# Three of seven first-layer chunks in three fp32r passes instead of one fp32 matmul

## The chip, the cores and the metric

The kernel runs on one core of a Trainium2 chip. The metric is the device time of one execution in microseconds (us), the median of three runs. One further execution was profiled, and all rows shown here come from that one.

## What is computed

39 embedding rows of 16 numbers are gathered for each of 512 samples; three layers of products of fields (a compressed interaction network) follow, and then a small dense network:

```python
def _cin_layer(X0, Xi, W, b):
    Wr = W.reshape(H, F0_, Fi)
    return jnp.einsum('hjk,bjd,bkd->bhd', Wr, X0, Xi) + b[None, :, None]
X0 = embedded_features              # (512, 39, 16)
Xi, res = X0, []
for W, b in Ws:                     # three layers, H = 128
    Xi = _cin_layer(X0, Xi, W, b)
    res.append(Xi.sum(axis=2))
z = jnp.concatenate(res, axis=1)
h = jnp.concatenate([z, dense_ctx], axis=1)
h = jnp.maximum(h @ W_top1 + b_top1, 0.0)
h = jnp.maximum(h @ W_top2 + b_top2, 0.0)
return h @ W_top3
```

## The kernel before

The 512 samples go through in 16 groups of 32 samples; a group is 512 columns (32 samples times 16 numbers), four tiles of 128. Each engine runs its own program, and an order made from a table of numbers (`FIRST`, `MIDDLE`, `LAST`) sets in which order its steps stand in a *body*, the work around one group. There are 16 bodies, 0 to 15. Body 0 has the order of `FIRST`; bodies 2 to 11 are a loop. Engines meet only at semaphores.

A body does this for its own group g, and prepares later groups beside it:

- **L0 to L39 (TensorE, `slot`).** The second layer: 40 slots, ten for each tile, of three matmuls each with 512 columns (384 in the last slot of a tile). x1 and the weights are split into a high and a low part of the type fp32r, and a slot is high times high, high times low, low times high (lines 482 to 484), into one of seven PSUM banks. A slot can start when ScalarE or VectorE has emptied its bank.
- **A, V (ScalarE, L625) and V, D (VectorE, L727 and L718).** They empty the banks: ScalarE scales 4 x 128 columns by an embedding number; VectorE adds the scaled bank to a sum (V), or multiplies and adds itself (D). The sums of a tile run one behind the other on VectorE.
- **R0 to R3 (GpSimd, `sum_up`, L803, L807, L812).** When VectorE is through with a tile, GpSimd folds its sum and adds the bias. R3 of a group stands at the start of the next body, ahead of that body's gathers.
- **O0 to O3 (TensorE, L490)** use what R0 to R3 made, and ScalarE copies the result out (L611).
- **M0 to M6 (TensorE, `first_layer`, L469).** The first layer of the next group, g + 1: seven chunks, each one fp32 matmul of 117 rows by 512 columns, summed in one PSUM bank. They stand between the slots. Their products of two fields (P0 to P6, `pairs`, L684) were made a body earlier by GpSimd, in place in the buffer `xb`; those of group 1 are made in body 0 (Q0 to Q6), those of group 0 by VectorE before body 0.
- **X (ScalarE L605, VectorE L690)** splits the result of M0 to M6 in two parts, for the slots of the next body.
- **G0 to G9 (GpSimd, `gather`, L785 and L789)** start the indirect loads of the rows of group g + 3. Bodies 13 to 15 have none.
- **E (TensorE, L457)** is four small transposes, once in a body.

In the middle order TensorE has M2 behind slot 10, M4 behind slot 19 and M6 behind slot 28. GpSimd has R3, G0 to G6, R0, G7 to G9, P0, P1, R1, P2 to P5, R2, P6. GpSimd, like the other engines, takes its steps strictly in this order, and so does TensorE.

Of the kernel before, what the change touches and what calls it, by code (L numbers as in the profile page):

```python
# [5 lines left out]
F32 = mybir.dt.float32  # L6
F32R = mybir.dt.float32r
I32 = mybir.dt.int32
ALU = mybir.AluOpType
# [9 lines left out]
P = 128  # L19
# [6 lines left out]
GC = GB * D  # L26
# [9 lines left out]
PP = NF * NSH  # L36
XROWS = 2 * NF - 20
XBASE = [17 - NSH * c for c in range(NCH - 1)] + [0]
SHIFTS = [[19 - base - r for r in range(NSH)] for base in XBASE]  # L39


# [9 lines left out]
def fields_of(k):  # L51
# [9 lines left out]
O_ACT = 1.3  # L61
MIDDLE = dict(m=[1.4 + 4.6 * c for c in range(NCH)], x1=(29.6, 30.6), o=[21, 30, 40, 50], e=24.5,
              n=[4.5, 14.5, 24.5, 34.5], g=[3 + 1.5 * i for i in range(QF)], p=[20 + 2.2 * c for c in range(NCH)],
              q=[], r=[12.5, 22.5, 32.5, 42.5], kinds=KINDS)
FIRST = dict(MIDDLE, m=[9 + 3.2 * c for c in range(NCH)], q=[0.1 * c for c in range(NCH)],
             g=[13, 15, 17, 19, 23, 25, 27, 29, 33, 34], p=[35 + 0.5 * c for c in range(NCH)])
LAST = dict(MIDDLE, o=[21, 30, 38, 50], kinds=KINDS_LAST)


# [17 lines left out]
def act_order(at):  # L87
    steps = [(t * NS + k, (at["kinds"][t][k], t, k)) for t in range(TG) for k in range(NS)
             if at["kinds"][t][k] != "D"]
    steps += [(at["e"] + 0.5, ("E", 0, 0)), (at["x1"][0], ("X", 0, 0))]  # L90
    return steps + [(s + O_ACT, ("O", t, 0)) for t, s in enumerate(at["o"])]


def pool_order(at):
    return [(x, (kind.upper(), i, 0)) for kind in "gpqr" for i, x in enumerate(at[kind])]


def in_bodies(order):
# [18 lines left out]
def there(g):  # L117

    return not isinstance(g, int) or 0 <= g < NG
# [58 lines left out]
    return count(g, SCALED, len(kinds) - kinds.count("D"))  # L178


def count(g, per_group, within):

    return g * per_group + within
# [7 lines left out]
def build(nc, table, ids, first_row, ident_in, w0a, w0b, w1, w2, b0, b1, b2,  # L191
          wt1, wt1c, bt1, wt2, bt2, wt3, ctx_t, xt, out):
    es = ExitStack()
    with es:
        def sb(name, shape, dt=F32):
            return es.enter_context(nc.sbuf_tensor(name, shape, dt))
# [9 lines left out]
        w0s = sb("w0s", [P, NCH, H])  # L206

        outer = sb("outer", [P, NJ, B])
        outer_flat = outer[:, :, :].rearrange("p j b -> p (j b)")
# [20 lines left out]
        z0 = sb("z0", [P, B])  # L230
        bias = sb("bias", [P, 16])
        b1r = sb("b1r", [P, H])
        h1 = sb("h1", [P, 4, B])

        y = [pb(f"y{i}")[:, :] for i in range(YB)]
        ps_x1 = pb("ps_x1")
# [13 lines left out]
        s_embt = [sem("s_embt0"), sem("s_embt1")]  # L250
        s_prod = sem("s_prod")
        s_prod_first = sem("s_prod_first")
        s_l0 = sem("s_l0")
        s_x1hi = sem("s_x1hi")
        s_x1 = sem("s_x1")
# [50 lines left out]
        h1_sb = [h1[:, m, :] for m in range(4)]  # L306
        h2_sb = [xa[:, m, :] for m in range(2)]


# [113 lines left out]
        def _(pe):  # L423
# [37 lines left out]
            def first_layer(g, par, c):  # L461
                if isinstance(g, int) and g == 0:
                    pe.wait_ge(s_prod_first, c + 1)
                else:
                    pe.wait_ge(s_prod, count(g, NCH, c + 1 - NCH))
                    if c == 0:

                        pe.wait_ge(s_x1, count(g, 2, 0))
                nc.tensor.matmul(ps_x1[:, :], w0s[0:PP, c, :], xb[0:PP, par, c, :], start=(c == 0),  # L469
                                 stop=(c == NCH - 1)).then_inc(s_l0, 1)  # L470

# [118 lines left out]
        def _(act):  # L590
# [96 lines left out]
        def _(dve):  # L687
# [90 lines left out]
        def _(pool):  # L778
# [131 lines left out]
```

## Time and profile before

| | us |
|---|---|
| median of 3 runs | 669.97 (668.79 to 670.13) |
| the profiled execution | 666.01 |
| its span, first to last instruction | 664.1 |
| TensorE busy in the span | 633.3 |
| VectorE busy | 547.1 |
| ScalarE busy | 483.7 |
| GpSimd busy | 404.6 |

The time outside the span is 1.9 us. TensorE matmuls are pipelined, so that busy times of neighbours overlap. A body takes 35.6 us once the kernel runs evenly; the times of one body recur in the next, 35.60 us later. The start lasts until about 40 us, and the last layer and the dense network take the stretch from about 610 us on.

### The profile page before, as it was taken

The page shows a single profiled execution, that of the slowest core. Times are in us where ns is not written, and L with a number is a line of the kernel's source. Part 1 is how long each engine was busy: PE and PEld are TensorE (multiplying, and loading weights), DVE is VectorE, ACT ScalarE, POOL GpSimd, SP SyncE. Part 2 cuts the span into 40 slices and gives each one's busy share as a digit, 9 for nine tenths or more (in the row PEclk, how much of TensorE's full clock was granted, in tenths as well). Part 3 has the DMA queues.
Part 4 walks back from the last instruction along what each step waited for, and adds up shares of the span by engine and source line. Part 5 has one row for each costly group of instructions (what it writes and reads, how often), then busy time and mean ns, then how long its engine had stood idle before and what let it go on. Part 6 is the DMA issues. An engine that isn't in the chain of part 4 may idle for free.

```text
span 664.1 us, 11748 instructions
## 1 busy us (share of the span) xinstructions
PE 633.3 (95%) x2502; PEld 457.1 (69%) x2502; DVE 547.1 (82%) x1357; ACT 483.7 (73%) x1695; POOL 404.6 (61%) x490
## 2 busy tenths in 40 slices
PE   0589999999999999999999999999999999999998
PEld 0257767777777777777777777777777777766563
DVE  2468888988898989898989889888989898888741
ACT  0347868787878778787878787877778787986742
POOL 5778877776858494858576776858492531122420
PEclk9999999999999999999999999999999999999999
DMA  7464242314140404031221314140404000600000
GB/s 214 110 168 103 59 117 46 93 15 125 14 124 9 127 7 128 7 100 36 66 71 42 95 18 119 14 123 9 129 7 130 2 5 0 239 5 1 0 1 0
DMA packets 66834, 44.52 MB, mean 67 GB/s; under 512 B 47457, under 2 KB 50401, under 8 KB 66546
## 3 DMA queue, kind: packets, MB, share of 16 engines
q1 hardware_dynamic: 61682, 42.85, 22.3%
q0 software_dynamic: 5120, 1.32, 2.9%
q8 instruction: 11, 0.18, 0.1%
q14 instruction: 21, 0.17, 0.1%
HBM read 40.89 MB, written 1.94 MB: 64 GB/s over the span
## 4 chain that ended last, share of the span: by engine, by line
PE 84%; POOL 7%; DVE 3%; issue 3%; DMA 2%; SPq 1%; ACT 0%; DVEq 0%; POOLq 0%
PE y L482 20%; PE y L483 19%; PE y L484 19%; PE ps_x L469 12%; PE y L490 5%; POOL rows L789 4%; POOL xb L684 2%; PE y L558 2%; PE y L537 2%; DVE acc L718 2%; DVE acc L727 1%; PE y L579 1%; PE y L569 1%; PE y L567 1%; PE y L568 1%
## 5 line engine op out<-in xcount | busy, mean ns | idle before, releaser
L625 ACT ACTIVATE y<-y,embs 128x128 f32<-128x128 f32 x1286 | 351.7, 354 | 69.8 <-PE y L484 68.2
L482 PE MATMUL y<-w_hi,x_hi 128*128 128x512 f32 (+1 forms) x640 | 301.6, 471 | 2.7 <-issue 1.6
L718 DVE SCALAR_TENSOR_TENSOR acc<-y,embs,acc 128x128 f32<-128x128 f32 x954 | 270.2, 345 | 15.8 <-PE y L484 0.5
L727 DVE TENSOR_TENSOR acc<-y,acc 128x512 f32<-128x512 f32 x322 | 222.0, 690 | 48.2 <-ACT y L625 32.8
L483 PE MATMUL y<-w_lo,x_hi 128*128 128x512 f32 (+1 forms) x640 | 247.6, 387 | 0.0
L484 PE MATMUL y<-w_hi,x_lo 128*128 128x512 f32 (+1 forms) x640 | 246.5, 385 | 0.0
L789 POOL DMA_INDIRECT rows<-in_table,idx x160 | 153.6, 960 | 55.7 <-issue 40.4
L482 PEld LDWEIGHTS y<-w_hi,x_hi 128*128 128x128 f32 x640 | 120.2, 188 | 56.0 <-issue 11.8
L483 PEld LDWEIGHTS y<-w_lo,x_hi 128*128 128x128 f32 x640 | 120.5, 188 | 44.0 <-issue 21.9
L803 POOL TENSOR_TENSOR halves<-acc 128x256 f32<-128x256 f32 x64 | 47.2, 737 | 148.8 <-DVE acc L718 135.8
L484 PEld LDWEIGHTS y<-w_hi,x_lo 128*128 128x128 f32 x640 | 120.2, 188 | 24.0
L684 POOL TENSOR_TENSOR xb<-xb,xa 117x512 f32<-117x512 f32 x105 | 132.6, 1290 | 1.3 <-DMA xb<-xt 1.1
L469 PE MATMUL ps_x<-xb,w0s 117*128 117x512 f32 x224 | 114.1, 593 | 2.3 <-DVE xb L684 2.2
L625 ACT ACTIVATE acc<-y,embs 128x128 f32<-128x128 f32 x256 | 73.2, 368 | 47.0 <-PE y L484 44.1
L469 PEld LDWEIGHTS ps_x<-xb,w0s 117*128 117x128 f32 x224 | 41.7, 189 | 13.9 <-DVE xb L684 5.7
L490 PE MATMUL y<-embd,x 128*128 128x320 f32 x128 | 45.3, 435 | 0.8 <-POOL x L812 0.8
L611 ACT COPY outer<-y 128x320 f32 (+1 forms) x64 | 30.2, 471 | 5.7 <-PE y L490 5.7
L812 POOL TENSOR_TENSOR x<-fold,b1r 128x128 f32<-128x128 f32 x64 | 29.4, 460 | 7.4 <-POOL fold L807 4.8
L807 POOL TENSOR_TENSOR fold<-halves 128x128 f32<-128x128 f32 x64 | 29.5, 460 | 5.0
L522 PE MATMUL y<-outer,ident 128*128 128x512 f32 x10 | 6.6, 827 | 22.8 <-ACT w_hi L646 22.8
L767 DVE TENSOR_TENSOR w_lo<-outer,w_hi 128x512 fp32r<-128x512 f32 x26 | 20.4, 840 | 9.1 <-ACT w_hi L670 9.1
L490 PEld LDWEIGHTS y<-embd,x 128*128 128x128 f32 x128 | 23.3, 188 | 5.4 <-DVE acc L718 1.3
(59 smaller groups left out, 219.9 us busy)
## 6 DMA issues: line engine op xcount, KB each, us to landing
xb<-xt SPq DMA_DIRECT2D x112, 234.0 KB
xa<-xt SPq DMA_DIRECT2D x16, 234.0 KB
rows<-in_table,idx POOLq DMA_INDIRECT x160, 2.5
outer<-in_w SPq DMA_DIRECT2D x1, 2496.0 KB, 13.4
xb<-in_w SPq DMA_DIRECT2D x1, 2496.0 KB, 10.5
embd<-embs SPq DMA_DIRECT2D x128, 10.0 KB
xt<-rows SPq DMA_DIRECT2D x80, 20.0 KB, 1.6
emb_t<-xt SPq DMA_DIRECT2D x16, 78.0 KB
```

What stands on the lines that cost most here:

```text
L469: nc.tensor.matmul(ps_x1[:, :], w0s[0:PP, c, :], xb[0:PP, par, c, :], start=(c == 0), stop=(c == NCH - 1)).then_inc(s_l0, 1)
L482: nc.tensor.matmul(o[:, 0:n], hi, w_hi[:, c], start=True, stop=False)
L483: nc.tensor.matmul(o[:, 0:n], hi, w_lo[:, c], start=False, stop=False)
L484: nc.tensor.matmul(o[:, 0:n], lo, w_hi[:, c], start=False, stop=True).then_inc(s_y, 1)
L490: nc.tensor.matmul(ps[:, 0:TB * NJ], x2[:, t, :], embd[:, par, t, :, :].rearrange("p b j -> p (b j)"), start=True, stop=True).then_inc(s_o ...
L611: nc.scalar.copy(outer[:, :, bass.ds(n * TB, TB)], ps[:, 0:TB * NJ].rearrange("p (b j) -> p j b", b=TB)).then_inc(s_outer_sb, 1)
L625: last = nc.scalar.mul(to[:, c], ps[:, c], embs[:, par, t, f:f + 1])
L684: return eng.tensor_tensor(xb[0:PP, par, c, :], xb[0:PP, par, c, :], xa[0:PP, par, :], ALU.mult)
L718: nc.vector.scalar_tensor_tensor(out=a[:, c], in0=ps[:, c], scalar=embs[:, par, t, f:f + 1], in1=a[:, c], op0=ALU.mult, op1=ALU.add).then_ ...
L727: nc.vector.tensor_tensor(a[:, 0:n], ps[:, 0:n], a[:, 0:n], ALU.add).then_inc(s_chain, 1)
L789: nc.gpsimd.indirect_dma_start(out=rows[:, par, i, :], out_offset=None, in_=table, in_offset=bass.IndirectOffsetOnAxis(ap=idx[:, par, i:i ...
L803: nc.gpsimd.tensor_tensor(halves[:, :], acc[:, t % 2, 0:2 * H], acc[:, t % 2, 2 * H:], ALU.add).then_inc(s_halves, 1)
```

## The change

The chunks 2, 4 and 6 of the first layer (`SPLIT`) are no longer one fp32 matmul each. For each of them ScalarE casts the 117 x 512 products to fp32r (a step S, `product_high`), GpSimd subtracts that from the products for the low part (a step T, `product_low`), and TensorE does three fp32r matmuls: high weights by high, low weights by high, high weights by low. TensorE waits ahead of them for T (`s_plo`). High and low parts have two buffers each, used in turn. The weights are split once at the start, three casts on ScalarE and three subtractions on VectorE, 128 x 128 each. Group 0 keeps the fp32 matmuls for all chunks. The buffer `h1` goes, to make room, and its content stands in `w2_raw` at the end.

```diff
+SPLIT = (2, 4, 6)
+NSP = len(SPLIT)
-              q=[], r=[12.5, 22.5, 32.5, 42.5], kinds=KINDS)
+              q=[], r=[12.5, 22.5, 32.5, 42.5], s=[1.5, 9, 17], t=[3.2, 12.7, 19], kinds=KINDS)
...
+             s=[6, 10.5, 17], t=[10.3, 12.7, 18.5])
...
+                if c in SPLIT and not (isinstance(g, int) and g == 0):
+                    i = SPLIT.index(c)
+                    if isinstance(g, int) and g == 1:
+                        pe.wait_ge(s_w0lo, 1)
+                    hi, lo = p_hi[turn(par, i)], p_lo[turn(par, i)]
+                    pe.wait_ge(s_plo, count(g, NSP, i + 1 - NSP))
+                    nc.tensor.matmul(ps_x1[:, :], w0_hi[0:PP, i, :], hi, start=False, stop=False)
+                    nc.tensor.matmul(ps_x1[:, :], w0_lo[0:PP, i, :], hi, start=False, stop=False)
+                    nc.tensor.matmul(ps_x1[:, :], w0_hi[0:PP, i, :], lo, start=False,
+                                     stop=(c == NCH - 1)).then_inc(s_l0, 1)
+                    return
...
+            def product_high(g, par, i):
+                c = SPLIT[i]
+                act.wait_ge(s_prod, count(g, NCH, c + 1 - NCH))
+
+                if i >= 2:
+                    act.wait_ge(s_l0, count(g, NCH, SPLIT[i - 2] + 1))
+                elif not (isinstance(g, int) and g == 1):
+                    act.wait_ge(s_l0, count(g, NCH, SPLIT[i - 2 + NSP] + 1 - NCH))
+                nc.scalar.copy(p_hi[turn(par, i)], xb[0:PP, par, c, :]).then_inc(s_phi, 1)
...
+            for i, c in enumerate(SPLIT):
+                last = nc.scalar.copy(w0_hi[:, i, :], w0s[:, c, :])
...
+            for i, c in enumerate(SPLIT):
+                last = nc.vector.tensor_tensor(w0_lo[:, i, :], w0s[:, c, :], w0_hi[:, i, :].bitcast(F32), ALU.subtract)
...
+            def product_low(g, par, i):
+
+                pool.wait_ge(s_phi, count(g, NSP, i + 1 - NSP))
+                nc.gpsimd.tensor_tensor(p_lo[turn(par, i)], xb[0:PP, par, SPLIT[i], :],
+                                        p_hi[turn(par, i)].bitcast(F32), ALU.subtract).then_inc(s_plo, 1)
```

What this makes of the order is seen best on GpSimd in body 1, which has the order of all bodies from there on. Before, from the gather G0 (with its index) to the gathers G7 to G9, with R0 between (`halves`, `fold`, `x`):

```order
L785 TENSOR_TENSOR idx<-ids_sb,first_sb 128x10 [waits s_xt]
L789 DMA rows<-in_table,idx 128x16 [waits s_idx]
L789 DMA rows<-in_table,idx 128x16 x6
L803 TENSOR_TENSOR halves<-acc 128x256 [waits s_fold,s_chain]
L807 TENSOR_TENSOR fold<-halves 128x128 [waits s_x2,s_halves]
L812 TENSOR_TENSOR x<-fold,b1r 128x128 [waits s_outer,s_fold]
L789 DMA rows<-in_table,idx 128x16 x3
```

The same place now (lines are those of the changed kernel; `parts` holds the high and low parts):

```order
L835 TENSOR_TENSOR idx<-ids_sb,first_sb 128x10 [waits s_xt]
L839 DMA rows<-in_table,idx 128x16 [waits s_idx]
L851 TENSOR_TENSOR parts<-xb,parts 117x512 [waits s_phi]
L839 DMA rows<-in_table,idx 128x16 x6
L859 TENSOR_TENSOR halves<-acc 128x256 [waits s_fold,s_chain]
L863 TENSOR_TENSOR fold<-halves 128x128 [waits s_x2,s_halves]
L868 TENSOR_TENSOR x<-fold,b1r 128x128 [waits s_outer,s_fold]
L851 TENSOR_TENSOR parts<-xb,parts 117x512 [waits s_phi]
L839 DMA rows<-in_table,idx 128x16 x3
L851 TENSOR_TENSOR parts<-xb,parts 117x512 [waits s_phi]
```

T0 (for chunk 2) now stands behind G0, T1 (for chunk 4) behind R0, and T2 (for chunk 6) behind G9. The second place is TensorE at M4 of the same body, between slot 19 (384 columns) and slot 20:

```order
L482 MATMUL y<-w_hi,x_hi 128x384 [waits s_chain]
L483 MATMUL y<-w_lo,x_hi 128x384
L484 MATMUL y<-w_hi,x_lo 128x384
L469 MATMUL ps_x<-xb,w0s 128x512 [waits s_prod]
L482 MATMUL y<-w_hi,x_hi 128x512 [waits s_chain]
```

M4 is one row here. The same place on TensorE in body 1 of the changed kernel:

```order
L512 MATMUL y<-w_hi,x_hi 128x384 [waits s_chain]
L513 MATMUL y<-w_lo,x_hi 128x384
L514 MATMUL y<-w_hi,x_lo 128x384
L494 MATMUL ps_x<-parts,w_hi 128x512 [waits s_plo,s_prod]
L495 MATMUL ps_x<-parts,w_lo 128x512
L496 MATMUL ps_x<-parts,w_hi 128x512
L512 MATMUL y<-w_hi,x_hi 128x512 [waits s_chain]
```

The place of M4 among the slots is the same, one matmul row has become three, and the first of them has a further semaphore to wait for, that of T. The third place is GpSimd in body 0. Now T0 stands behind all seven products of group 1 (the last of them is the first row here), and T1 behind R0:

```order
L730 TENSOR_TENSOR xb<-xb,xa 117x512 [waits s_ab1_6]
L851 TENSOR_TENSOR parts<-xb,parts 117x512 [waits s_phi]
L859 TENSOR_TENSOR halves<-acc 128x256 [waits s_fold,s_chain]
L863 TENSOR_TENSOR fold<-halves 128x128 [waits s_x2,s_halves]
L868 TENSOR_TENSOR x<-fold,b1r 128x128 [waits s_fold]
L851 TENSOR_TENSOR parts<-xb,parts 117x512 [waits s_phi]
L835 TENSOR_TENSOR idx<-ids_sb,first_sb 128x10 [waits s_xt]
```

Before, R0 followed the last product directly, and the index of G0 followed R0.

## Rows read from the trace of the kernel before

**Rows 1.** The page: busy time of each engine.

```profile
PE 633.3 (95%) x2502; PEld 457.1 (69%) x2502; DVE 547.1 (82%) x1357; ACT 483.7 (73%) x1695; POOL 404.6 (61%) x490
```

**Rows 2.** Stretches: one period; columns us, busy by engine (xinstructions), granted clock, DMA.

```profile
313.76:349.36 35.60, 35.60 (x147) 26.79 (x147) 31.89 (x83) 28.32 (x103) 24.64 (x30) 1.00 0.25 64
```

**Rows 3.** Timeline of TensorE, body 11: start, us; chunks M2 and M4.

```profile
442.60 1.02 PE L469 MATMUL ps_x<-xb,w0s 117*128 117x512 f32 x2
...
450.33 1.02 PE L469 MATMUL ps_x<-xb,w0s 117*128 117x512 f32 x2
```

**Rows 4.** Chain that ended last, 436 to 472 us: start, us on the chain.

```profile
450.50 0.86 PE ps_x L469 x2
...
451.60 0.23 PE y L483
```

**Rows 5.** Timeline of GpSimd, body 11: R3, G0, G6, R0 (first, last).

```profile
436.56 0.74 POOL L803 TENSOR_TENSOR halves<-acc 128x256 f32<-128x256 f32 x1 [5.99 <-DVE acc L718]
...
439.36 0.98 POOL L789 DMA_INDIRECT rows<-in_table,idx  x1 [0.82 <-POOL idx L785]
...
446.89 0.94 POOL L789 DMA_INDIRECT rows<-in_table,idx  x1 [0.30 <-issue]
447.84 0.76 POOL L803 TENSOR_TENSOR halves<-acc 128x256 f32<-128x256 f32 x1
...
449.29 0.46 POOL L812 TENSOR_TENSOR x<-fold,b1r 128x128 f32<-128x128 f32 x1 [0.16 <-POOL fold L807]
```

**Rows 6.** Lines L684 and L841 on GpSimd: duration ns min/median/max.

```profile
L684 POOL TENSOR_TENSOR xb<-xb,xa x105: 1260/1291/1315, 46.0 to 536.1; 117x512 f32<-117x512 f32 x105
...
L841 POOL TENSOR_TENSOR x_lo<-xb,x_hi x13: 728/740/1227, 616.9 to 640.3; 128x256 fp32r<-128x256 f32 x13
```

**Rows 7.** Timeline of VectorE, body 10: slot 26, and the last row ahead of R3.

```profile
423.86 0.69 DVE L727 TENSOR_TENSOR acc<-y,acc 128x512 f32<-128x512 f32 x1 [0.62 <-ACT y L625]
...
435.62 0.87 DVE L718 SCALAR_TENSOR_TENSOR acc<-y,embs,acc 128x128 f32<-128x128 f32 x3
```

**Rows 8.** Timeline of ScalarE, bodies 10 and 11: slots 26, 8, 20.

```profile
422.62 1.12 ACT L625 ACTIVATE y<-y,embs 128x128 f32<-128x128 f32 x4 [1.05 <-PE y L484]
...
441.05 1.12 ACT L625 ACTIVATE y<-y,embs 128x128 f32<-128x128 f32 x4 [1.10 <-PE y L484]
...
452.19 1.14 ACT L625 ACTIVATE acc<-y,embs 128x128 f32<-128x128 f32 x4 [1.06 <-PE y L484]
```

**Rows 9.** Timeline of GpSimd, bodies 0 and 1: Q0-Q6, R2, R3, G0, R0.

```profile
46.00 8.76 POOL L684 TENSOR_TENSOR xb<-xb,xa 117x512 f32<-117x512 f32 x7 [1.07 <-DMA xb<-xt]
...
70.44 0.73 POOL L803 TENSOR_TENSOR halves<-acc 128x256 f32<-128x256 f32 x1 [1.52 <-DVE acc L718]
...
84.67 0.45 POOL L812 TENSOR_TENSOR x<-fold,b1r 128x128 f32<-128x128 f32 x1
...
86.09 0.98 POOL L789 DMA_INDIRECT rows<-in_table,idx  x1 [0.81 <-POOL idx L785]
...
95.94 0.47 POOL L812 TENSOR_TENSOR x<-fold,b1r 128x128 f32<-128x128 f32 x1
```

**Rows 10.** Timeline of TensorE, bodies 0 and 1: M2, O3 waiting, M2.

```profile
53.31 1.02 PE L469 MATMUL ps_x<-xb,w0s 117*128 117x512 f32 x2
...
85.27 0.78 PE L490 MATMUL y<-embd,x 128*128 128x320 f32 x2 [0.83 <-POOL x L812]
...
86.57 1.02 PE L469 MATMUL ps_x<-xb,w0s 117*128 117x512 f32 x2
```

**Rows 11.** Groups by form: count, busy us, mean ns, idle before.

```profile
L469 PEld LDWEIGHTS ps_x<-xb,w0s 117*128 117x128 f32 x224 | 41.7, 189 | 13.9 <-DVE xb L684 5.7 <-POOL xb L684 0.5 <-issue 0.2
...
L646 ACT CAST w_hi<-outer 128x512 fp32r<-128x512 f32 x9 | 4.8, 613 | 8.5 <-DMA outer<-in_w 8.5
```

**Rows 12.** Timeline of ScalarE and VectorE at the start, two waits.

```profile
29.82 0.29 ACT L598 COPY embs<-y 128x160 f32<-128x160 f32 x1 [5.20 <-PE y L457]
...
43.58 0.69 DVE L727 TENSOR_TENSOR acc<-y,acc 128x512 f32<-128x512 f32 x1 [2.80 <-ACT y L625]
```

More of the change, by code:

```diff
@@ L63 @@
               n=[4.5, 14.5, 24.5, 34.5], g=[3 + 1.5 * i for i in range(QF)], p=[20 + 2.2 * c for c in range(NCH)],
-              q=[], r=[12.5, 22.5, 32.5, 42.5], kinds=KINDS)
+              q=[], r=[12.5, 22.5, 32.5, 42.5], s=[1.5, 9, 17], t=[3.2, 12.7, 19], kinds=KINDS)
 FIRST = dict(MIDDLE, m=[9 + 3.2 * c for c in range(NCH)], q=[0.1 * c for c in range(NCH)],
-             g=[13, 15, 17, 19, 23, 25, 27, 29, 33, 34], p=[35 + 0.5 * c for c in range(NCH)])
+             g=[13, 15, 17, 19, 23, 25, 27, 29, 33, 34], p=[35 + 0.5 * c for c in range(NCH)],
+             s=[6, 10.5, 17], t=[10.3, 12.7, 18.5])
 LAST = dict(MIDDLE, o=[21, 30, 38, 50], kinds=KINDS_LAST)
@@ L90, in act_order @@
     steps += [(at["e"] + 0.5, ("E", 0, 0)), (at["x1"][0], ("X", 0, 0))]
+    steps += [(x, ("S", i, 0)) for i, x in enumerate(at["s"])]
     return steps + [(s + O_ACT, ("O", t, 0)) for t, s in enumerate(at["o"])]
 def pool_order(at):
-    return [(x, (kind.upper(), i, 0)) for kind in "gpqr" for i, x in enumerate(at[kind])]
+    return [(x, (kind.upper(), i, 0)) for kind in "gpqrt" for i, x in enumerate(at[kind])]
 def in_bodies(order):
@@ L178, in scaled, with turn @@
     return count(g, SCALED, len(kinds) - kinds.count("D"))
+def turn(par, i):
+    return (NSP * par + i) % 2
 def count(g, per_group, within):
@@ L206, in build @@
         w0s = sb("w0s", [P, NCH, H])
+        w0_hi = sb("w0_hi", [P, NSP, H], F32R)
+        w0_lo = sb("w0_lo", [P, NSP, H], F32R)
         outer = sb("outer", [P, NJ, B])
@@ L232, in build @@
         b1r = sb("b1r", [P, H])
-        h1 = sb("h1", [P, 4, B])
+        parts = sb("parts", [P, 4, GC], F32R)
         y = [pb(f"y{i}")[:, :] for i in range(YB)]
@@ L252, in build @@
         s_prod_first = sem("s_prod_first")
+        s_w0hi = sem("s_w0hi")
+        s_w0lo = sem("s_w0lo")
+        s_phi = sem("s_phi")
+        s_plo = sem("s_plo")
         s_l0 = sem("s_l0")
@@ L305, in build @@
         x_sum0, x_sum2 = z0[:, :], x2[:, :, :].rearrange("p t h -> p (t h)")
-        h1_sb = [h1[:, m, :] for m in range(4)]
+        p_hi, p_lo = [parts[0:PP, i, :] for i in (0, 1)], [parts[0:PP, i, :] for i in (2, 3)]
+        h1_sb = [w2_raw[:, m * B:(m + 1) * B] for m in range(4)]
         h2_sb = [xa[:, m, :] for m in range(2)]
@@ L636, in body @@
                         x1_out(g + 1, 1 - par)
+                    elif kind == "S" and there(g + 1):
+                        product_high(g + 1, 1 - par, a)
                     elif kind == "O" and there(g if own else g - 1):
@@ L646, in _ @@
                 nc.scalar.copy(w_hi[:, c], w1_raw[:, c]).then_inc(s_w1hi, 1)
+            act.wait_ge(s_w0sum, 1)
+            for i, c in enumerate(SPLIT):
+                last = nc.scalar.copy(w0_hi[:, i, :], w0s[:, c, :])
+            last.then_inc(s_w0hi, 1)
             fields_out(0, 0, y[YB - 1])
@@ L755, in _ @@
             x1_low(0, 0)
+            dve.wait_ge(s_w0hi, 1)
+            for i, c in enumerate(SPLIT):
+                last = nc.vector.tensor_tensor(w0_lo[:, i, :], w0s[:, c, :], w0_hi[:, i, :].bitcast(F32), ALU.subtract)
+            last.then_inc(s_w0lo, 1)
             body(0, 0)
@@ L821, in body @@
                         pairs(g + 1, 1 - par, i)
+                    elif kind == "T" and there(g + 1):
+                        product_low(g + 1, 1 - par, i)
                     elif kind == "R" and there(g if own else g - 1):
```

## The prediction

> **What bounds the kernel now.** I read the page first, for who is busy: TensorE 633.3 us, VectorE 547.1, ScalarE 483.7, GpSimd 404.6 [rows 1]. Then one period of 35.60 us: TensorE is busy in all of it, VectorE 31.89, ScalarE 28.32, GpSimd 24.64, at full granted clock (1.00, which is 2.4 GHz) [rows 2]. So a body costs what TensorE's instructions cost, and any shorter matmul is a gain, as long as TensorE waits for nobody. That is the first thing to see, and it speaks for the change.
>
> The second thing to see is the ring behind it, read from the timelines, since the engines take their steps in order. TensorE starts M4 at 450.33 [rows 3], which is 414.73 one period of 35.60 earlier. Behind it, ScalarE at slot 26 waits 1.05 us for TensorE [rows 8], VectorE waits 0.62 for ScalarE at 423.86, and runs from there through 14 rows, none with a further wait, up to 435.62 + 0.87 = 436.49 [rows 7], where GpSimd, idle for 5.99 us, is released and starts R3 at 436.56 [rows 5]. From there GpSimd works through G0 to G6 to R0, whose last row ends at 449.29 + 0.46 = 449.75 [rows 5], with no wait on another engine. So from M4 to R3 it is 436.56 - 414.73 = 21.83 us, from R3 to the end of R0 13.19, together 35.02. Today that is no ring: M4 needs nothing from R0. There are 0.58 us between the end of R0 and M4.
>
> **The change part by part.**
>
> *What it removes.* A chunk in fp32 takes 0.86 us on the chain, an fp32r pass with 512 columns 0.23 [rows 4], so three passes take 0.68 to 0.69 and a chunk gives back about 0.18. With 3 chunks in 15 bodies (0 to 14) that is 45 x 0.18 = 8.1 us, or 0.54 a body. The three new weight loads lie beneath the running passes, as those of the slots do.
>
> *What it adds on ScalarE.* Three casts a body. The nearest row, a cast of 128 x 512, takes 0.613 us [rows 11], in all 1.84 a body, against 28.32 busy of 35.60 [rows 2]. S0 stands behind slot 1, S1 between slots 8 and 10, S2 between 16 and 18; around them ScalarE waits for TensorE anyway, 1.10 us at slot 8 and 1.06 at slot 20 [rows 8]. Behind a late S stand the scalings, and behind these VectorE's sums; without the cover it would be 0.61 for each, 1.84 a body. I take nothing.
>
> *What it adds at the start.* Three casts of the first-layer weights, at most 3 x 0.613 [rows 11], ahead of a copy for which ScalarE waits 5.20 us; and three subtractions on VectorE, each at most the 0.69 of a 128 x 512 sum [rows 7], 2.1 together, ahead of a sum for which VectorE waits 2.80 [rows 12]. I take nothing; uncovered it would be 2 us once.
>
> *What it adds on GpSimd.* T of 117 x 512 is not in the trace. Two rows bound it: the products of the same shape, 1.260 to 1.315 us, and the 128 x 256 subtraction to fp32r, which takes 0.728 at its fastest and 1.227 at its slowest [rows 6], 1.7 times as much. So T costs 1.26 to about 2.2. I take 1.29: the products run beside the same VectorE work as T will. The Trainium skill ("GPSIMD Engine Reference", Key points) says that GpSimd shares its SBUF interfaces with VectorE and is slowed by VectorE instructions with two SBUF inputs. By that rule T stays at 1.29, as VectorE's work in a body reads one operand from PSUM; its last-layer subtractions, beside which the 1.227 stands, read two from SBUF. The trace agrees: beside that work 105 products keep within 0.06. By the rule the sum is the one below, by the slow row alone it would be that of the last rival, 721.
>
> *What the new wait costs.* T0 stands between G0 and G1 and T1 behind R0, and M4 waits for T1. T0 pushes all behind it by 1.29, less what it hides of the 0.30 "issue" ahead of the next gather [rows 5]: 1.0 to 1.3, I take 1.2. So T1 ends at 449.75 + 1.2 + 1.29 = 452.24. From there to the matmul I add 0.3: O3, which once waited for GpSimd, started at 85.27 [rows 10], 0.15 behind the end of R3 at 84.67 + 0.45 = 85.12 [rows 9], and the weight load of 0.189 [rows 11] is then in the open. M4 would start at 452.5 in place of 450.33, 2.2 late, and all slots behind it with it: TensorE takes nothing out of order. Now the ring closes, for slot 26, VectorE's stretch and so the next R3 and T1 are late as well. One turn is 35.02 - 0.18 (a shorter M4) + 1.2 + 1.29 + 0.3 = 37.63 us, 2.03 above the period of today. GpSimd itself is not full: 35.60 - 5.99 + 3 x 1.29 = 33.5 of 37.63.
>
> M2 has room: G0 ends at 439.36 + 0.98 = 440.34, T0 at 441.63, ready at 441.93 against M2 at 442.60 [rows 3, 5]. M6 stands nine slots behind M4, at least 9 x 0.68 = 6.1, and T2 ends three gathers and itself behind T1, 3 x (0.94 + 0.30) + 1.29 = 5.0 [rows 5].
>
> *Body 0* has T0 behind the seven products, which end at 46.00 + 8.76 = 54.76 [rows 9]. M2 can start at 54.76 + 1.29 + 0.3 = 56.35, and does so today at 53.31 [rows 10]: 3.0 late. (S0 there waits for the third product, which ends at 46.00 + 3 x 1.25 = 49.75, and ScalarE's scalings wait behind it; with seven banks between them and TensorE I estimate that this holds TensorE no longer than T0 does, and lies beside it.) GpSimd's three T's there cost it 3 x 1.29, but it waits 1.52 for VectorE at R2 [rows 9], and VectorE is 3.0 late too, so what follows is 3.0 late and no more.
>
> *Body 1.* G0 ends at 86.09 + 0.98 = 87.07, so M2 is ready at 87.07 + 3.0 + 1.29 + 0.3 = 91.7, today 86.57 [rows 9, 10]: 5.1 late. R0 ends at 95.94 + 0.47 = 96.41, so M4 is ready at 96.41 + 3.0 + 1.2 + 1.29 + 0.3 = 102.2, where today it starts ten periods ahead of 450.33, at 94.33: 7.9 late.
>
> *Bodies 2 to 12* each add 2.03: 11 x 2.03 = 22.3. Bodies 13 and 14 have no gathers, seven fewer steps ahead of R0, so T1 is in time and the gain shows: from M4 of body 12 on eight shorter chunks give back 8 x 0.18 = 1.4.
>
> **Sum.** 7.9 + 22.3 - 1.4 = 28.8 us more. The profiled execution takes 666.01 (span 664.1), which becomes 694.8, a ratio of 1.043. The median of the runs is 669.97, 0.6% above the profiled one, so 669.97 x 1.043 = 699.
>
> **The rivals.**
>
> *All is hidden (the other side).* TensorE stays the bound and gives back 8.1 us: 658 profiled, 662 in the median. For it: TensorE is busy throughout. Against it: T1 would have to end by 450.03, and R0 alone ends at 449.75. It decides at 2.2 us: were seven gathers with their gaps that much shorter than in the rows, there would be no wait.
>
> *The ring does not close.* TensorE waits once, 7.9 us up to body 1; then VectorE, which is idle 3.7 of 35.60 [rows 2], catches up, R3 comes earlier against TensorE, and the rest runs at 35.06: 7.9 - 13 x 0.54 = 0.9 more, 671. Against it: at 423.86 VectorE has nothing left to catch up, as it waits for ScalarE and this for TensorE.
>
> *T is slowed.* With T at 1.7 x 1.29 = 2.2 one turn is 2 x 0.9 = 1.8 longer: body 0 and 1 cost 0.9 + 1.8 more, eleven bodies 19.8, in all about 22 more: 721. It is the rule of the Trainium skill's page turned against the change, if T or the casts share a port in a way that the products do not. Against it: 105 products stay within 1.26 to 1.315.
>
> **How the numbers follow.** The ring closed with T near 1.29: 0.78, time 699. Its own range is 691 to 707: T 1.26 to 1.35, the push of T0 1.0 to 1.3 and the start of the matmul 0.15 to 0.45 make up to 0.4 a turn, 5 us, and runs differ by 1. T slowed 0.08, all hidden 0.07, ring open 0.06, and 0.01 for anything else. Range for 8 in 10: 688 to 711, which leaves out the three rivals and reaches part of the way to a slower T. What a measurement of this kernel can tell from no change is about 0.2%. Slower: 0.78 + 0.08 and half of the open ring and the rest, 0.90; same 0.03; faster 0.07.
>
> **What the profile after would show.** TensorE's busy share falls, with a wait of about 2.2 us for GpSimd's T ahead of the split M4 in each of the bodies 1 to 12, none ahead of M6, one of about 3 ahead of M2 in body 0. The transposes E stand 37.6 apart in the loop and about 35.1 apart at the end. T takes 1.29, S 0.61, VectorE's and ScalarE's rows keep their lengths, and GpSimd's wait ahead of R3 shrinks to about 37.6 - 33.0 = 4.6. I am wrong if the transposes stand 35.1 apart all along (no wait), if they do so after two bodies (no ring), or if T takes much over 1.3. A granted clock below 1.00 during the waits would be a further cost, which is not in the sum.

## The result and the profile after

| | us |
|---|---|
| median after, 4 runs | 699.62 (697.70 to 699.88) |
| median before, 4 runs | 669.43 (668.79 to 670.13) |
| ratio | 1.0445 [1.0422, 1.0467] |
| profiled execution after, its span | 699.88, 698.0 |

The medians differ by 30.2 us, the two profiled executions by 33.9. The page of the kernel after begins so (the rows on busy time answer to [rows 1]; the last is the page's chain that ended last, by engine):

```profile
span 698.0 us, 12052 instructions
...
PE 639.7 (92%) x2547; PEld 468.9 (67%) x2547; DVE 546.4 (78%) x1360; ACT 505.6 (72%) x1743; POOL 460.1 (66%) x535
...
PE 38%; POOL 35%; issue 16%; DVE 5%; ACT 2%; DMA 2%; POOLq 1%; SPq 1%; DVEq 0%; ACTq 0%
```

No engine is full, and a third of the chain runs through GpSimd, which is itself busy for 66% of the span. That is what a ring through several engines looks like on a page. TensorE's waits say where it enters (line waiting, line waited for: us in total, times, longest):

```profile
PE ps_x L494 <- POOL parts L851: 25.8, 13, 2.6
...
PE y L512 <- DVE acc L773: 2.7, 2, 2.4
```

L494 is the first of the three passes of a split chunk, L851 is T. Stretches of the kernel after, against [rows 2]: a body of the loop, the last body, then four stretches that the next part needs (us, busy by engine, granted clock, DMA):

```profile
372.86:410.28 37.42, 35.41 (x151) 27.30 (x150) 31.90 (x83) 29.73 (x106) 28.79 (x34) 1.00 0.25 61
557.72:592.93 35.21, 35.21 (x150) 27.22 (x150) 31.37 (x82) 29.66 (x106) 16.40 (x20) 1.00 0.02 3
52.00:55.40 3.40, 3.40 (x7) 2.04 (x8) 3.15 (x9) 2.84 (x10) 3.40 (x3) 0.56 0.29 34
93.00:96.40 3.40, 3.40 (x10) 2.65 (x9) 0.92 (x2) 1.47 (x5) 2.49 (x4) 0.55 0.44 120
141.00:144.40 3.40, 3.40 (x9) 2.71 (x10) 0.20 (x1) 0.80 (x3) 2.78 (x4) 0.52 0.06 5
646.00:652.80 6.80, 6.80 (x10) 2.49 (x9) 4.98 (x6) 5.91 (x13) 3.47 (x4) 0.52 0.00 0
```

A body takes 37.4 us in place of 35.60, and 35.2 where there are no gathers. The last four stretches ran at about half of the full clock, that is at 1.2 GHz. [rows 2] had 1.00, and the profiled execution of before a mean of 1.00.

GpSimd in one body of the loop, against [rows 5] (start, us, then what it waited):

```profile
388.87 0.74 POOL L859 TENSOR_TENSOR halves<-acc 128x256 f32<-128x256 f32 x1 [4.45 <-DVE acc L764]
...
391.67 0.98 POOL L839 DMA_INDIRECT rows<-in_table,idx  x1 [0.82 <-POOL idx L835]
392.68 1.29 POOL L851 TENSOR_TENSOR parts<-xb,parts 117x512 fp32r<-117x512 f32 x1
394.13 0.96 POOL L839 DMA_INDIRECT rows<-in_table,idx  x1 [0.16 <-issue]
...
402.79 0.45 POOL L868 TENSOR_TENSOR x<-fold,b1r 128x128 f32<-128x128 f32 x1 [0.16 <-POOL fold L863]
403.20 1.27 POOL L851 TENSOR_TENSOR parts<-xb,parts 117x512 fp32r<-117x512 f32 x1
```

And TensorE in the same body, against [rows 3]: M2, M4, then E.

```profile
394.77 0.40 PE L494 MATMUL ps_x<-parts,w_hi 117*128 117x512 f32 x1
...
404.52 0.50 PE L494 MATMUL ps_x<-parts,w_hi 117*128 117x512 f32 x1 [2.01 <-POOL parts L851]
404.85 0.40 PE L495 MATMUL ps_x<-parts,w_lo 117*128 117x512 f32 x1
...
410.28 0.44 PE L476 MATMUL y<-ident,emb_t 40*128 40x40 f32 x4
```

R3 starts at 388.87, T0 stands among the gathers, T1 ends at 403.20 + 1.27 = 404.47, and M4 starts at 404.52. M2 waits for nothing. The turn can be read off: 404.47 - 388.87 = 15.60 on GpSimd, 0.05 to M4, and the rest of 37.44, 21.79, from M4 through ScalarE and VectorE to the next R3.

### The profile page after: what moved, and what is told of

Read it like the earlier page. It is cut to its first block, busy times and chain, and to the rows that moved or that the text cites. A ratio compares the mean times of both kernels' runs of the same rounds, so it can differ in the third digit from the quotient of the medians.

```text
span 698.0 us, 12052 instructions
## 1 busy us (share of the span) xinstructions
PE 639.7 (92%) x2547; PEld 468.9 (67%) x2547; DVE 546.4 (78%) x1360; ACT 505.6 (72%) x1743; POOL 460.1 (66%) x535
## 4 chain that ended last, share of the span: by engine, by line
PE 38%; POOL 35%; issue 16%; DVE 5%; ACT 2%; DMA 2%; POOLq 1%; SPq 1%; DVEq 0%; ACTq 0%
POOL rows L839 14%; POOL xb L730 9%; PE y L512 8%; PE y L514 8%; PE y L513 8%; POOL parts L851 5%; POOL halves L859 3%; DVE acc L764 3%; POOL fold L863 2%; PE y L520 2%; PE ps_x L499 2%; DVE acc L773 2%; PE y L567 2%; PE y L588 2%; ACT y L665 2%
## 5 line engine op out<-in xcount | busy, mean ns | idle before, releaser
L512 PE MATMUL y<-w_hi,x_hi 128*128 128x512 f32 (+1 forms) x640 | 285.4, 446 | 5.4 <-DVE acc L773 2.7
L499 PE MATMUL ps_x<-xb,w0s 117*128 117x512 f32 x134 | 69.1, 601 | 1.4 <-DVE xb L730 1.1
L851 POOL TENSOR_TENSOR parts<-xb,parts 117x512 fp32r<-117x512 f32 x45 | 58.0, 1289 | 3.2 <-ACT parts L646 2.8
L494 PE MATMUL ps_x<-parts,w_hi 117*128 117x512 f32 x45 | 19.4, 432 | 25.8 <-POOL parts L851 25.8
L651 ACT COPY outer<-y 128x320 f32 (+1 forms) x64 | 30.2, 471 | 5.7 <-PE y L520 5.7
L646 ACT CAST parts<-xb 117x512 fp32r<-117x512 f32 x45 | 29.4, 653 | 4.5 <-POOL xb L730 4.5
L499 PEld LDWEIGHTS ps_x<-xb,w0s 117*128 117x128 f32 x134 | 25.2, 191 | 10.5 <-DVE xb L730 4.6
```

The costliest lines, as they stand in the source:

```text
L512: nc.tensor.matmul(o[:, 0:n], hi, w_hi[:, c], start=True, stop=False)
L851: nc.gpsimd.tensor_tensor(p_lo[turn(par, i)], xb[0:PP, par, SPLIT[i], :], p_hi[turn(par, i)].bitcast(F32), ALU.subtract).then_inc(s_plo, 1)
```

## Where the time went, turn by turn

E stands once in a body, so the distance of the first transposes of E gives the length of a turn, worked out here from the rows of that line in each trace. The first E stands at the start; the column "0" is the way from it to the E of body 0.

| kernel | 0 | 1 | 2 | 3 to 12, each | 13, 14 | from the last E to the end |
|---|---|---|---|---|---|---|
| before | 33.24 | 37.56 | 35.61 | 35.60 | 35.61 | 101.2 |
| after | 36.38 | 42.10 | 39.74 | 37.37 to 37.51 | 35.2 | 105.0 |
| e1_t1_ahead | 35.49 | 40.83 | 36.09 | 36.01, then 35.63 to 35.79 | 35.3 | 103.3 |
| e2_passes_alone | 32.18 | 37.54 | 35.27 | 35.14 | 35.2 | 103.5 |
| e3_casts_alone | 35.34 | 38.74 | 37.35 | 36.47, then 35.6 and 36.1 in turn | 35.7 | 105.0 |
| e4_wait_alone | 35.81 | 43.84 | 39.93 | 37.54 to 37.66 | 35.6 | 101.5 |
| e5_one_gather | 36.15 | 40.88 | 36.95 | 36.17 to 36.27 | 35.2 | 105.0 |
| e7_body0_spared | 34.64 | 42.10 | 39.71 | 37.36 to 37.48, once 39.01 | 35.2 | 105.0 |
| e8_wait_filled | 34.25 | 42.72 | 38.17 | 37.36 to 37.54 | 35.2 | 105.1 |
| e10_s0_later | 38.20 | 42.09 | 38.15 | 37.37 to 37.51 | 35.2 | 105.1 |
| e11_s0_t0 | 32.70 | 44.66 | 39.68 | 37.40 to 37.50 | 35.2 | 105.1 |
| e6_best | 33.06 | 38.74 | 35.27 | 35.13 | 35.2 | 105.1 |
| e9_best_r0 | 32.06 | 37.51 | 35.81 | 35.14 | 35.2 | 103.5 |

After less before, with the part of the forecast's sum that it answers to:

| part | forecast | measured |
|---|---|---|
| up to the first E | 0 | +0.6 |
| bodies 0 and 1 | +7.9 | 3.14 + 4.54 = +7.7 |
| body 2 | +2.03 | +4.1 |
| ten bodies of the loop | +20.3 | +18.4 |
| the last two | -1.4 | -0.8 |
| behind the last E | 0 | +3.9 |
| sum | +28.8 | +33.9 |

## The experiments

The theory is the ring: M4 waits for T1, T1 stands behind seven gathers, T0 and R0, and what M4 holds up comes back to R3. Its rivals: the casts hold ScalarE and through it VectorE; the added load slows GpSimd's other work; TensorE is slow after a wait because its clock falls.

**e1_t1_ahead: T1 ahead of the last three gathers.** One number of the order; every instruction stays.

```diff
-              q=[], r=[12.5, 22.5, 32.5, 42.5], s=[1.5, 9, 17], t=[3.2, 12.7, 19], kinds=KINDS)
+              q=[], r=[12.5, 22.5, 32.5, 42.5], s=[1.5, 9, 17], t=[3.2, 8, 19], kinds=KINDS)
```

> One number in the middle order is changed: T1 stands behind G3 in place of behind R0. All work is the same, and GpSimd does as much as in the changed kernel. Ring theory (M4 waits for T1, which stands behind six gathers and R0, and the next R3 waits for what M4 held up): T1 ends some 5 us earlier than M4 needs it, the transposes stand 35.1 to 35.6 apart in the loop in place of 37.4, and the time is 668 to 676, 24 to 31 us under the changed kernel; what is left above the kernel before is from bodies 0 to 2. Load theory (GpSimd has 3.9 us more to do in a body, wherever that stands, and R0 to R3 come late by it): R0 comes later still, the transposes stay at 37 and the time within 5 us of 699.6. ScalarE theory (the three casts hold the scalings): no change either, 699.

Measured: 675.26 (674.25 to 676.17), ratio 1.0107 [1.0079, 1.0135]. The waits of TensorE's L494 for T are down from 13 to one:

```profile
PE ps_x L494 <- POOL parts L851: 1.8, 1, 1.8
```

So the place of T1 in GpSimd's queue, and not its work or the casts of ScalarE, made most of the loss. The loop is at 35.7, not yet below 35.60. What is left is a second, smaller way through GpSimd: R1 and R2 come late behind the three T's, and the weight loads of O1 and O2, which need their results, wait for them, in the turns 3 to 12 of the table (line waiting, line waited for: us in total, times, longest). In the loop of the kernels before and after no O waits in this way.

```profile
PEld y L520 <- POOL x L868: 7.8, 19, 0.7
```

**e2_passes_alone: the passes, with S and T left out of the bodies.** The parts are filled once at the start with weights in place of the products.

```diff
-                    pe.wait_ge(s_plo, count(g, NSP, i + 1 - NSP))
...
-                    elif kind == "S" and there(g + 1):
-                        product_high(g + 1, 1 - par, a)
...
-                    elif kind == "T" and there(g + 1):
-                        product_low(g + 1, 1 - par, i)
```

> The split chunks alone: TensorE does its three fp32r passes for chunks 2, 4 and 6, but the parts are copied once at the start from other data, and the casts and subtractions of the bodies are left out (so the first layer is not computed). Ring theory: TensorE has nobody new to wait for, 45 chunks of 0.18 us less, 8 us under the kernel before: 659 to 663. A theory in which three fp32r passes with their three weight loads are no shorter than one fp32 matmul: 668 to 670, or slower.

Measured: 661.65 (660.91 to 662.63), 0.9901 [0.9874, 0.9928], and 35.14 a body. The passes give back 35.60 - 35.14 = 0.46 a body, 6.9 in 15 bodies, where 0.54 and 8.1 were forecast.

**e3_casts_alone: S and T run, the matmuls stay fp32 and wait for neither.**

```diff
-                if c in SPLIT and not (isinstance(g, int) and g == 0):
+                if False:
...
-                if i >= 2:
-                    act.wait_ge(s_l0, count(g, NCH, SPLIT[i - 2] + 1))
-                elif not (isinstance(g, int) and g == 1):
-                    act.wait_ge(s_l0, count(g, NCH, SPLIT[i - 2 + NSP] + 1 - NCH))
+                if i >= 2 or not (isinstance(g, int) and g == 1):
+                    act.wait_ge(s_plo, count(g, NSP, i - 1 - NSP))
```

> The casts of ScalarE and the subtractions of GpSimd in their places, but TensorE does all chunks in fp32 and waits for none of them; their results are used by nobody. Ring theory: nothing closes it, the loop runs at 35.60, and only body 0, where the first cast holds ScalarE's scalings until the third product is made, and GpSimd's fuller bodies 0 and 1 cost something: 0 to 5 us over the kernel before, 669 to 675. Load theory and ScalarE theory: the same work is there, so most of the 30 us are, 690 to 700.

Measured: 678.48 (674.6 to 678.99), 1.0136 [1.0094, 1.0178], more than the 669 to 675 expected: the load alone is not free. In the profiled execution bodies 0 to 3 cost 5.9 us more than before; 2.36 of it is a wait at slot 12 of body 0, which the changed kernel has too. The loop takes 35.6 and 36.1 in turn, and behind the last E there are 3.8 more, in code that no variant touches. But without the wait the loop keeps to within 0.5 us a turn of before, so the load is not what makes 37.4. In the longer turns TensorE's matmuls show no wait, but its weight loads do: those of two O's in each wait for the result of a late R, as in e1. In one such turn (start, us, then what the load waited):

```profile
290.02 0.30 PEld L524 LDWEIGHTS y<-embd,x 128*128 128x128 f32 x2 [0.35 <-POOL x L870]
296.87 0.30 PEld L524 LDWEIGHTS y<-embd,x 128*128 128x128 f32 x2 [0.38 <-POOL x L870]
```

The turns of 35.6 between them have no such wait. Why it is every second turn stays open.

**e4_wait_alone: the wait for T, and behind it the old fp32 matmul.**

```diff
                     pe.wait_ge(s_plo, count(g, NSP, i + 1 - NSP))
-                    nc.tensor.matmul(ps_x1[:, :], w0_hi[0:PP, i, :], hi, start=False, stop=False)
-                    nc.tensor.matmul(ps_x1[:, :], w0_lo[0:PP, i, :], hi, start=False, stop=False)
...
-                    return
```

> Casts and subtractions in place, and TensorE waits for the subtraction ahead of chunks 2, 4 and 6 as in the changed kernel, but then does the fp32 matmul of before. Ring theory: the ring is closed as before and one turn is 0.18 us longer (M4 in fp32), the transposes stand 37.6 apart, and the time is 701 to 705. A theory in which the fp32r passes are what is slow: 669 to 676.

Measured: 699.49 (699.1 to 703.57), 1.0485 [1.0444, 1.0526], where 701 to 705 were expected: with the old matmuls, the whole loss.

```profile
PE ps_x L493 <- POOL parts L845: 24.1, 13, 2.5
```

The loop is at 37.6, hardly longer than after though TensorE has 0.46 more to do in each body. That is the mark of a ring which passes TensorE at M4 only: of the three chunks one lies in it.

**e5_one_gather: one gather moved from ahead of T1 to behind it.**

```diff
-              n=[4.5, 14.5, 24.5, 34.5], g=[3 + 1.5 * i for i in range(QF)], p=[20 + 2.2 * c for c in range(NCH)],
+              n=[4.5, 14.5, 24.5, 34.5], g=[3, 4.5, 6, 7.5, 9, 10.5, 12.8, 13.5, 15, 16.5], p=[20 + 2.2 * c for c in range(NCH)],
```

> The changed kernel with one gather, G6, moved from ahead of R0 to behind T1, in all bodies but the first; nothing else. A gather with its gap takes 1.25 us on GpSimd. Ring theory: one turn is shorter by that, 37.44 - 1.25 = 36.2 between transposes in the loop, and 12 bodies give about 15 us: 683 to 687. A theory in which the wait is set by something other than the queue of steps ahead of T1 (the cast behind it, the subtraction's own length): no change, 699.

Measured: 681.32 (679.09 to 682.96), 1.0182 [1.0143, 1.0221], somewhat under the 683 to 687 expected; the turn is as expected. A gather takes 0.95 and 0.30 of issue, and the turn went from 37.44 to 36.21, 1.23 less. M4 in one body of its loop:

```profile
427.58 0.50 PE L494 MATMUL ps_x<-parts,w_hi 117*128 117x512 f32 x1 [0.84 <-POOL parts L851]
```

What is taken out of the ring comes off the turn one for one, and the wait falls by nearly as much (2.01 to 0.84).

**e7_body0_spared: all chunks of group 1 in fp32, so that body 0 has no S and no T.** The orders stay.

```diff
-                if c in SPLIT and not (isinstance(g, int) and g == 0):
+                if c in SPLIT and not (isinstance(g, int) and g <= 1):
...
-                    pe.wait_ge(s_plo, count(g, NSP, i + 1 - NSP))
+                    pe.wait_ge(s_plo, count(g, NSP, i + 1 - 2 * NSP))
...
-                    elif kind == "T" and there(g + 1):
+                    elif kind == "T" and there(g + 1) and body_of(g) != "first":
```

> The changed kernel, but group 1 keeps the fp32 matmul for all chunks, so that body 0 has no cast and no subtraction. Ring theory: the loop is untouched, 37.4 between transposes; body 0 takes its 33.2 us again in place of 36.4, and body 1 is shorter by what body 0 had made late on GpSimd: 692 to 697, 3 to 7 us under the changed kernel. If body 0 cost nothing of its own: 699.

Measured: 698.15 (697.91 to 698.61), 1.0447 [1.0411, 1.0484], above the 692 to 697 expected. Body 0 fell by 1.7 and not by the 3.2 expected; some 1.1 of it went to 3.4 us at half clock from 32.4 on, behind a wait of 2.58 for the products of group 0, in which S and T have no part (TensorE is busy for 30.46 us of body 0, against 29.30 before). Bodies 1 and 2 stayed as they were after the change. The lateness of body 1 is made in body 1: from the start of R2 in body 0 to the end of T1 in body 1 GpSimd waits for no other engine, and takes 28.4 us in both kernels (70.95 to 99.34 here, 74.16 to 102.54 after the change).

**e8_wait_filled: nine matmuls with zero weights ahead of the wait at M4.** They add nothing to the sum; TensorE is busy where it waited.

```diff
+                    if i == 1 and not (isinstance(g, int) and g in (1, 14, 15)):
+                        for _ in range(9):
+                            nc.tensor.matmul(ps_x1[:, :], w_zero[0:PP, :], w_hi[0:PP, 0:512], start=False, stop=False)
```

> The changed kernel with nine more fp32r matmuls with zero weights (2.0 us, they add zero) on TensorE ahead of its wait at M4, in bodies 1 to 12. The wait is as long as before, but TensorE is busy in most of it. Ring theory: M4 starts when T1 is through, whatever TensorE does until then, so the loop stays at 37.4 and the time within 2 us of 699 but for the clock. If the granted clock of 0.5 that is seen for a few us in bodies 1 and 2 follows from the waits at M4, it is 1.00 in body 2 now and the time is 1.5 to 4 us lower. A theory in which TensorE's work sets the period: 12 x 2.0 = 24 us more, 720.

Measured: 697.26 (695.87 to 698.68), 1.0433 [1.0394, 1.0472]. In the ten loop bodies TensorE shows no wait at M4 now (0.56 us are left in body 2), and the nine fill it:

```profile
399.27 2.25 PE L496 MATMUL ps_x<-w_hi,w_zero 117*128 117x512 f32 x9
401.50 0.50 PE L498 MATMUL ps_x<-parts,w_hi 117*128 117x512 f32 x1
```

The loop is unchanged at 37.5: a TensorE that is busy throughout is not yet what bounds a kernel. Of the bodies that were filled, body 2 alone is shorter, 38.17 for 39.74: after its wait TensorE had dropped to half clock there, and here it did not. That the filling is the reason is not shown: in e10 (below) nothing fills that wait (2.58 us), the clock stays at 1.00 all the same, and body 2 takes 38.15.

**e10_s0_later and e11_s0_t0: body 0.** After the change, TensorE waits in body 0 not at M2 but earlier. In the profile after, ScalarE's S0 (L646), VectorE and TensorE stand so, each idle for the one ahead of it. ScalarE's timeline:

```profile
49.58 0.62 ACT L646 CAST parts<-xb 117x512 fp32r<-117x512 f32 x1 [4.45 <-POOL xb L730]
```

VectorE's:

```profile
51.25 0.69 DVE L773 TENSOR_TENSOR acc<-y,acc 128x512 f32<-128x512 f32 x1 [3.34 <-ACT y L665]
```

And TensorE's, with M2 of body 0 (53.31 before, [rows 10]):

```profile
51.99 0.50 PE L512 MATMUL y<-w_hi,x_hi 128*128 128x512 f32 x1 [2.35 <-DVE acc L773]
...
57.37 0.40 PE L494 MATMUL ps_x<-parts,w_hi 117*128 117x512 f32 x1
```

So e10 puts S0 and S1 later in ScalarE's order of body 0, and e11 also puts T0 ahead of the last three of GpSimd's seven products there.

```diff
-             s=[6, 10.5, 17], t=[10.3, 12.7, 18.5])
+             s=[10.4, 14.5, 17], t=[10.3, 12.7, 18.5])
```

```diff
-             s=[6, 10.5, 17], t=[10.3, 12.7, 18.5])
+             s=[10.4, 14.5, 17], t=[0.35, 12.7, 18.5])
```

> The changed kernel with the casts of body 0 two and four slots later on ScalarE (S0 behind slot 10, where its product is ready, S1 behind slot 14); nothing else. In the changed kernel S0 stood in body 0 ahead of slot 6, waited 4.45 us for its product, and slot 12 waited 2.35 for its bank. If that was what body 0 paid and T0 was in time, body 0 is short again, 33 to 34.5 us between the first transposes in place of 36.4. If the wait for T0, which stands behind all seven products, lies in parallel as the prediction had it, slot 12 no longer waits, M2 does instead, for some 3 us, and body 0 stays at 35.5 to 36.5; the time is 697 to 700 either way in the loop's terms, since the loop is untouched at 37.4.

> As the run with the later casts, and in body 0 GpSimd's T0 stands behind the fourth product in place of behind the seventh. Both waits of body 0 are taken away: no wait at slot 12 and none at M2, 33 to 34 us between the first transposes. Bodies 1 and on are as in the changed kernel but for GpSimd's lateness; the time is 2 to 4 us under the changed kernel, 695 to 698. If body 0 stays at 36, what it pays is neither of the two.

Measured: e10 699.34 (697.43 to 701.52), 1.0483 [1.0444, 1.0521]; e11 697.67 (695.85 to 698.98), 1.0456 [1.0420, 1.0492]; both times are within what was expected. In e10 the wait for S0 is gone, and the one for T0 stands in its place, at M2 of body 0:

```profile
56.01 0.77 PE L494 MATMUL ps_x<-parts,w_hi 117*128 117x512 f32 x1 [2.65 <-POOL parts L851]
```

Body 0 took 38.20 there, more than either case expected (33 to 34.5, or 35.5 to 36.5): 6.8 us of it, from 55.45 on, ran at half clock. In e11 body 0 waits for neither (32.70 us), and body 1 takes it back (44.66), at an O, the products and M2, and with 6.8 us at half clock:

```profile
77.56 1.13 PE L499 MATMUL ps_x<-xb,w0s 117*128 117x512 f32 x2 [1.27 <-POOL xb L730]
86.84 0.78 PE L520 MATMUL y<-embd,x 128*128 128x320 f32 x2 [1.98 <-POOL x L868]
90.08 0.77 PE L494 MATMUL ps_x<-parts,w_hi 117*128 117x512 f32 x1 [1.45 <-POOL parts L851]
```

Bodies 0 and 1 together take 70.8 us before, 78.5 after, 77.4 in e11 and 76.7 in e7. The last three hold 6.8 us at half clock each, so TensorE's waits from 45 us on say more: 0.8 before, 6.4 after, 5.2 in e11 and 3.6 in e7. Of what the first of the two is spared, the second takes back a part, and with no S and T in body 0 at all half of the added waits are still there.

**e6_best and e9_best_r0: the same passes, another order.** From the runs above: body 0 spared, as in e7, T0 and T1 ahead of gathers, and R0 to R2 earlier among these, so that the O's, which use what R0 to R3 make, wait less. e9 differs from e6 in the place of R0 alone.

```diff
-              q=[], r=[12.5, 22.5, 32.5, 42.5], s=[1.5, 9, 17], t=[3.2, 12.7, 19], kinds=KINDS)
+              q=[], r=[10.7, 19.5, 28, 42.5], s=[1.5, 9, 17], t=[2.8, 8, 19], kinds=KINDS)
...
-             s=[6, 10.5, 17], t=[10.3, 12.7, 18.5])
+             r=[12.5, 22.5, 32.5, 42.5])
```

```diff
-              q=[], r=[10.7, 19.5, 28, 42.5], s=[1.5, 9, 17], t=[2.8, 8, 19], kinds=KINDS)
+              q=[], r=[9.5, 19.5, 28, 42.5], s=[1.5, 9, 17], t=[2.8, 8, 19], kinds=KINDS)
```

> The order made from what the runs so far show: in the middle order T0 stands ahead of G0, T1 behind G3, R0 behind G5, R1 ahead of the products, R2 two products earlier, and group 1 keeps the fp32 matmul for all chunks, so that body 0 is as before. Ring theory: no wait of TensorE on GpSimd is left in the loop, the transposes stand 35.1 apart, and the 8 us of the passes less some 0.5 for group 1 come out: 659 to 664, faster than the kernel before. Load theory: GpSimd is some 33 of 35 us busy and something of its own comes late every body: 669 or more.

> The fastest order so far with R0 behind G4 in place of G5. There TensorE waited once, 1.3 us, for R0 of body 1, as GpSimd comes late out of body 0. One gather less ahead of R0 makes it 1.25 us earlier: that wait shrinks to 0.3 or less, body 1 takes 37.6 in place of 38.7, the loop stays at 35.13, and the time is about 1 us lower, 661 to 664. If something else held body 1, no change: 663.8.

Measured, 7 runs each: e6 663.79 (662.56 to 665.07), 0.9932 [0.9908, 0.9956]; e9 662.12 (660.55 to 664.25), 0.9927 [0.9901, 0.9953]. The two intervals overlap, so which is better is not told; both beat the kernel before. A body of e9:

```profile
400.00:435.14 35.14, 35.14 (x151) 27.38 (x150) 31.90 (x83) 29.65 (x106) 28.87 (x35) 1.00 0.26 68
```

TensorE has no idle time in it, and no weight load of an O waits for an R, with the busy times of ScalarE and GpSimd as after the change (29.7 and 28.8). The whole gain of the passes, 0.46 a body, is to be had with S and T in every body of the loop: all that stood against it there was the order.

## Why the prediction was right, and where it was wrong

The mechanism that was forecast as the likeliest, a ring closed by M4's wait for T1, is shown: taking T1 out of its place removes it (e1), the wait without the passes has all of it (e4), the passes without the wait gain (e2), and a gather out of the ring takes its own length off the turn (e5). The clock does not make the turn of 37.4: it stands at 1.00 in the loop. The three rivals of the forecast fall. It is not all hidden: there are 13 waits, at M2 of body 1 and at M4 of bodies 1 to 12. The ring does not stay open: the turn is 37.4 through body 12. T is not slowed: 45 T's lie within 1.262 and 1.313 (line L851, then S; duration in ns: least, median, greatest).

```profile
L851 POOL TENSOR_TENSOR parts<-xb,parts x45: 1262/1294/1313, 54.4 to 587.3; 117x512 fp32r<-117x512 f32 x45
```

The same view of S:

```profile
L646 ACT CAST parts<-xb x45: 618/637/698, 49.6 to 586.6; 117x512 fp32r<-117x512 f32 x45
```

T was forecast at 1.29 and S at 0.61; the medians are 1.294 and 0.637. The Trainium skill ("GPSIMD Engine Reference", Key points) names contention between GpSimd and VectorE instructions with two SBUF inputs. VectorE's work beside these T's reads one operand from PSUM, and the trace agrees: their median is 1.294.

Also as forecast: M4 waits 2.0 (about 2.2), M2 and M6 of the loop do not wait, GpSimd's idle time ahead of R3 is 4.45 (4.6), VectorE is busy 31.90 in a body (31.89 in [rows 2]), and the last bodies take 35.2 (35.1).

Four steps missed:

- *Body 0, a wait of about 3 ahead of M2, with S0's hold beside it.* TensorE did not wait at M2. S0's wait came first, 2.35 at slot 12; e3, in which nothing waits for T, has the same (2.36). T0 alone would have held TensorE 2.65, as e10 shows (M2 at 56.01 there, 56.35 in the forecast), so S0 held it no longer than T0 does, as the forecast says. But it was S0's wait that was paid: behind it TensorE ran at half clock, and T0, which ended at 54.43 + 1.26 = 55.69 on GpSimd, was 1.7 ahead of M2 at 57.37. So the step named as the cause was the wrong one, and that its size, 3.0, was close to the measured 3.14 is luck. The 3.14 is 2.7 of waits from 45 us on and some 2 of the clock, less 0.5 for the passes and 1.2 for less idle time ahead of 45 us, which differs from run to run (3.9 before, 2.7 after, 4.2 in e7).
- *The granted clock.* The forecast named it as a cost outside the sum, and it came. After the waits of bodies 0, 1 and 2 there are 3.4 us at half clock each. In body 2 it cost 1.6 us: 39.74 against 38.15 in e10, with the same wait and the clock at 1.00, and 38.17 in e8. In body 0 TensorE was busy for 30.98 us, against 28.67, 29.36 and 29.12 in e2, e8 and e11, which do the same matmuls there at 1.00: 1.6 to 2.3. In body 1 M4 still waits 1.02 us for T1 behind the fall, and GpSimd waits for no other engine on the way to it, so the fall there cost nothing of its own.
- *The turn, 37.63.* It was 37.44. The way from T1 to M4 was given 0.3 and took 0.05, GpSimd's stretch 15.60 for 15.68, and the way from M4 to R3 21.79 for 21.65. M4's shorter matmul gave less there than the 0.18 assumed: a first pass behind a wait takes 404.85 - 404.52 = 0.33 to the next, where others take 0.24. Ten turns were forecast at 20.3 and took 18.4.
- *The gain, 0.54 a body.* It was 0.46 (e2).

Nor did the sum have the 3.9 us behind the last E. They go with 6.8 us at half clock at 646.0, in the last layers, where the change moves one buffer and nothing else. Other kernels, the quicker ones e2 and e9 too, have some of it, and the runs of before as well: their mean granted clock goes with their time, though where in them it fell is not on record. Of 12 runs of before beside e9, the three with a mean of 1.000 took 664.55 to 665.62, the three with 0.997 took 666.49 to 667.26, the five with 0.995 took 668.30 to 669.16 and the one with 0.992 took 669.59. The profiled execution of before was one with 1.000. So 33.9 between the profiles holds some 3.9 that, by all of this, is none of the change's, and 30.0 is left, near the 30.2 of the medians. With it the profiled execution, forecast at 694.8, came to 699.88. Against that 30.0 the forecast's 28.8 has errors of both signs: too much for ten turns (1.9), too little for body 2 (2.1), the start and the last bodies (0.6 each). That the median came out within 1 us of 699 owes something to that, and so to luck.

## What to carry to other kernels

Before a wait is added between two engines that each take their steps in order, add up the stretches all the way round, back to the waiting instruction, and compare the sum with the period: here 35.02 of 35.60 was taken already, while the page showed GpSimd idle for 39% of the time. It is then the place of the new step in its queue that decides, more than its length: five numbers in the table of orders, and a first body left as it was, turned 4% slower into 0.7% faster with the same instructions in the loop. And an engine at 100% that is said to be the bound may be so by half a microsecond; the next ring is to be looked for before its work is shortened.

## What the runs showed of the hardware that was not expected

- A wait of TensorE can cost a second time, through its clock, and not every wait does. After 2.35 us at 51.99, 1.78 at 92.25 and 2.59 at 140.82 the clock fell to about half for 3.4 us. In the ten loop turns, waits of 2.0 us left it at 1.00 in the profile after; in e7, which has the same waits, it fell once (39.01 for 37.4). In body 2 of e10 a wait of 2.58 left it at 1.00, where 2.59 in the profile after had not. What tells these apart is open.
- The clock also fell while TensorE was hardly idle, in the last layers. By trace, the way from the last E to the end is 101.2 to 101.5 us without that (before, e4), 103.3 to 103.5 with 3.4 us at half clock (e1, e2, e9), and 105.0 to 105.1 with 6.8 (after, e3, e5 to e8, e10, e11). That is about 0.6 us lost for each microsecond at half clock.
- Three fp32r passes take less off a chunk of fp32 than the lengths alone say: 0.46 a body, 0.15 for each chunk, in place of 0.18.
